# Second attention of a four-stage stack: the product of probabilities and values laid out by rows of the array instead of by DVE transposes, with a new order of the work

## The chip, the cores and the metric

The kernel runs on one core of one Trainium2 chip. The time is that of the whole kernel on the device in microseconds, from its first to its last instruction with what the launch adds, and lower is better. The median over the runs is what is compared.

## The reference

64 batches of 256 tokens, 256 wide, pass four residual stages:

```
x = x + tanh(g_xattn[0]) * attention0(layernorm(x), ctx)        # 16 heads of 64
x = x + tanh(g_ffn[0])   * experts0(layernorm(x))               # 8 experts, softmax gate with a threshold
x = x + tanh(g_xattn[1]) * attention1(layernorm(x), ctx, ctx)   # 16 heads of 16
x = x + tanh(g_ffn[1])   * experts1(layernorm(x))               # only 512 tokens, top 2 of 8 experts
```

The context of a batch has 120 rows. The change is in `attention1`, for each batch and each of its 16 heads:

```
qh, kh, vh = (proj(q, wq, bq), proj(k, wk, bk), proj(v, wv, bv))     # 16 heads, 16 wide
scores = jnp.einsum('bhqd,bhkd->bhqk', qh, kh) / np.sqrt(DK)
attn = jax.nn.softmax(scores, axis=-1)
out = jnp.einsum('bhqk,bhkd->bhqd', attn, vh)
```

All is float32; the projections and scores are computed as three matmuls of rounded high and low parts (fp32r), the products with the context and with the probabilities as plain float32 matmuls.

## The kernel before

**The stages.** A loop over the batches keeps five of them in flight. A step's first letter says whose it is: `n` is the next batch (load, layer norm, projections of keys, values and queries of `attention0`, maxima of its scores), `x` the current one (`attention0`: `x_st` scores of four heads, `x_pv` product with the values, `x_mul` division by the sums, `x_hi` split into high and low parts, `x_out` output projection), `p` its gate and context, `y` the batch behind (`y_ffn` experts, `y_k`, `y_v`, `y_q` projections of `attention1`, `y_max` maxima, `y_st` scores and exponentials, `y_pv`, `y_mul`, `y_hi`), and `z` the one behind that (`z_hi`, `z_out`, store). `experts1` runs once, behind the loop.

**The order.** Every engine works in order. The tuple `ORDER` lists all steps of one turn of the loop, and each engine runs those steps of the list that it has code for. So the list fixes at the same time the order on TensorE, VectorE, ScalarE, GpSimd and SyncE. Semaphores hold a step until its inputs are there.

**The ring.** Four PSUM banks `g0` to `g3` form a ring for most products. The steps in `FILLS` take them in turn, in the order of the list; a step fills a bank only when the bank's last user has emptied it (`to_fill`, `full`, `empty`). A turn has 50 fills. Four other banks, `scores`, hold the scores; two of them are also `pv`, the output of `x_pv`, `x_out` and `z_out`.

**What TensorE does for a head pair.** In `attention0` the values of a head stand beside 64 columns of ones, so one matmul gives the weighted sum in rows 0 to 63 and the sum of the probabilities, repeated, in rows 64 to 127. ScalarE inverts those sums as exp(-ln(s)) (`invert`, L595 and L597), and VectorE multiplies the two halves (`normalised`, L1007).

**The second attention before.** The values stand in `vx1` as 32 columns for a head: 16 of the head and 16 of ones. `y_pv` m (m is 0 or 1, eight heads each) is 8 matmuls, each of 120 rows by 32 columns against 256 moving columns. Each goes to one of the four groups of 32 rows of a ring bank, so that four stand side by side in the array. The trace lists each float32 matmul as two records, 16 for a step. The result has a head's 16 values over 16 rows that repeat its sum, and two heads side by side. `y_mul` m on VectorE turns it by a transpose of 32x32 blocks (L1018), inverts the sums (L1020), multiplies (L1022), and transposes back (L1025) into `an`. ScalarE and VectorE then split `an` with a bias (L611, L1122).

`y_st` m on TensorE computes the scores of eight heads into all four banks of `scores`: 32 fp32r matmuls in groups of four, each with 32 rows of the array (L772, L776). ScalarE then makes two exponentials of 1024 columns (L576), named e = 2m and 2m+1, into the two halves of `prob`. The exponential e = 2 waits for `y_pv` 0 to be complete, since it overwrites the half that this reads.

Of the kernel before, what the change touches and what calls it, by code (L numbers as in the profile page):

```python
# [167 lines left out]
def flamingo_stack(nc, x, ctx, gates, wq, wk, wv, wo, bo, gate_b, ew, eb, w1, w1k, w1v, bqkv1, bo1,  # L168
                   router_idx, router_w, gu, gu_b, dn, dn_b, out):
    es = ExitStack()  # L170
    with es:
# [69 lines left out]
        vx1 = sb("vx1", [P, H * P])  # L241
        turned, y_an, y_sums = sb("turned", [P, HR1, S // 32, 32]), sb("y_an", [P, S // 32, HR1, DH1]), sb("y_sums", [P, HR1, S // 32])
# [4 lines left out]
        vx1_rows = vx1[:, 0:2 * H * DH1].rearrange("p (h c) -> p h c", c=2 * DH1)  # L247
# [24 lines left out]
        x_logged = signal("x_logged", NPAIR)  # L272
# [9 lines left out]
        y_scored, y_probs = signal("y_scored", KD), signal("y_probs", QUADS)  # L282
        y_turned, y_attn = signal("y_turned", 4), signal("y_attn", 2)
# [62 lines left out]
        ZEROED, CONST = 10, 13  # L346
# [126 lines left out]
        def _(act):  # L473
# [791 lines left out]
```

## Time and profile before

| | |
|---|---|
| median of 3 runs | 3987.34 us (3984.86 to 3989.64) |
| the profiled execution, its own time | 3989.64 us |
| its span, first to last instruction | 3987.9 us |
| TensorE busy | 3868.0 us, 97% |
| VectorE busy | 2946.5 us, 74% |
| ScalarE busy | 2068.6 us, 52% |
| GpSimd busy | 1065.3 us, 27% |
| moved by DMA | 64.79 MB, 16 GB/s |

The profile is one execution. An engine's busy time is the union of its instructions' durations. Matmuls are pipelined, one starts while the one before it still drains; so what a matmul takes from TensorE is read from start to start in the timeline, not from its duration. A timeline row merges equal instructions that follow one another, and its length reaches to the end of the last.

### The profile page before, as it was taken

What the parts mean: (1) busy time and instruction counts of PE and PEld (TensorE: products, weight loads), DVE (VectorE), ACT (ScalarE), POOL (GpSimd) and SP (SyncE); (2) the same over time, 40 slices, a digit from 0 to 9 for tenths busy, and PEclk for the clock granted to TensorE, in tenths of its full rate; (3) what the DMA queues carried; (4) which work ended last, traced back from release to release, by engine and by line L of the source; (5) the groups of instructions that cost most, each with busy time, mean ns of one, the idle gap of its engine ahead of it and who ended that gap; (6) DMA issues with size and microseconds to landing.
All of it is one profiled execution on the core that took longest, in us unless ns stands there. A gap on an engine that the chain in (4) does not pass through costs nothing.

```text
span 3987.9 us, 90593 instructions
## 1 busy us (share of the span) xinstructions
PE 3868.0 (97%) x30740; PEld 3196.4 (80%) x30740; DVE 2946.5 (74%) x6752; ACT 2068.6 (52%) x3881; POOL 1065.3 (27%) x1301
## 2 busy tenths in 40 slices
PE   5999999999999999999999999999999999999959
PEld 4788888888888888888888888888888888888845
DVE  3777777777777777777777777777777777777756
ACT  4555555555555555555555555555555555555521
POOL 2223222322323322322332232332232233223210
PEclk9999999999999999999999999999999999999979
DMA  2000000000000000000000000000000000000001
GB/s 87 14 16 9 15 14 9 15 14 9 15 14 13 12 15 14 9 15 14 9 15 14 9 15 14 10 15 15 14 9 15 14 9 15 14 9 15 11 28 53
DMA packets 57906, 64.79 MB, mean 16 GB/s; under 512 B 5232, under 2 KB 54672, under 8 KB 57104
## 3 DMA queue, kind: packets, MB, share of 16 engines
q10 hardware_dynamic: 34688, 32.52, 2.6%
q1 hardware_dynamic: 23184, 31.81, 2.3%
q8 instruction: 22, 0.36, 0.0%
q14 instruction: 12, 0.10, 0.0%
HBM read 47.01 MB, written 17.30 MB: 16 GB/s over the span
## 4 chain that ended last, share of the span: by engine, by line
PE 92%; ACT 3%; issue 2%; DVE 2%; DMA 1%; POOL 0%; DVEq 0%; SPq 0%; POOLq 0%; ACTq 0%
PE g L647 29%; PE g L653 16%; PE scores L647 12%; PE scores L789 12%; PE scores L743 6%; PE g L798 3%; PE scores L772 3%; PE g L667 2%; ACT prob L576 2%; PE g L710 2%; PE scores L747 1%; PE g L721 1%; PE g L728 1%; PE g L677 1%; PE scores L776 1%
## 5 line engine op out<-in xcount | busy, mean ns | idle before, releaser
L576 ACT ACTIVATE prob<-scores 120x1024 f32<-120x1024 f32 x512 | 510.6, 1023 | 478.7 <-PE scores L747 329.4
L1112 DVE SCALAR_TENSOR_TENSOR x<-g,lg_w,x 128x256 f32<-128x256 f32 x1024 | 494.7, 483 | 195.4 <-PE g L647 173.1
L456 POOL TENSOR_TENSOR q_lo<-an,q_hi 128x256 fp32r<-128x256 f32 x512 | 369.2, 732 | 772.6 <-ACT q_hi L607 772.6
L789 PE MATMUL scores<-prob,vx 120*128 120x256 f32 x2048 | 548.0, 390 | 3.8 <-DVE an L1007 2.7
L1007 DVE TENSOR_TENSOR an<-scores,inv 64x256 f32<-64x256 f32 x1024 | 423.6, 414 | 126.7 <-ACT inv L597 118.9
L647 PE MATMUL g<-ew_hi,yT_hi 128*128 128x512 f32 x1024 | 462.8, 452 | 0.0
L595 ACT ACTIVATE inv<-scores 64x512 f32<-64x512 f32 x512 | 304.1, 594 | 296.5 <-PE scores L789 288.2
L1051 DVE TENSOR_REDUCE y_nm<-g 128x4 f32<-128x480 f32 x512 | 300.9, 650 | 184.4 <-PE g L721 184.4
L789 PEld LDWEIGHTS scores<-prob,vx 120*128 120x128 f32 x2048 | 358.3, 190 | 70.3 <-ACT prob L576 2.8
L647 PE MATMUL g<-ew_lo,yT_hi 128*128 128x512 f32 x1024 | 405.0, 396 | 0.0
L647 PE MATMUL g<-ew_hi,yT_lo 128*128 128x512 f32 x1024 | 403.4, 394 | 0.0
L442 POOL TENSOR_TENSOR kbd_hi<-k_hi,own_row 128x480 fp32r<-128x480 f32 x64 | 73.9, 1155 | 1048.4 <-DVE k_lo L1037 1048.4
L597 ACT ACTIVATE inv<-inv 64x512 f32<-64x512 f32 x512 | 323.4, 632 | 16.3
L647 PE MATMUL scores<-wo_hi,q_hi 128*128 128x256 f32 x1024 | 325.6, 318 | 1.1 <-DVE an L1007 0.9
L1051 DVE TENSOR_REDUCE x_nm<-g 128x4 f32<-128x480 f32 x512 | 304.1, 645 | 6.1 <-PE g L710 5.0
L647 PE MATMUL g<-xT_hi,wq_hi 128*128 128x256 f32 x1024 | 296.7, 290 | 0.0
L647 PE MATMUL scores<-wo_hi,q_lo 128*128 128x256 f32 x1024 | 288.3, 282 | 0.0
L647 PE MATMUL scores<-wo_lo,q_hi 128*128 128x256 f32 x1024 | 287.1, 280 | 0.0
L647 PE MATMUL g<-xT_lo,wq_hi 128*128 128x256 f32 x1024 | 285.9, 279 | 0.0
L647 PE MATMUL g<-xT_hi,wq_lo 128*128 128x256 f32 x1024 | 285.7, 279 | 0.0
L497 ACT CAST q_hi<-g 128x512 fp32r<-128x512 f32 x256 | 150.2, 587 | 231.4 <-PE g L647 231.4
L449 POOL TENSOR_TENSOR kmx<-kT_hi,half 128x960 fp32r<-128x960 f32 x128 | 228.7, 1787 | 87.7 <-ACT kT_hi L497 87.7
(208 smaller groups left out, 9355.0 us busy)
## 6 DMA issues: line engine op xcount, KB each, us to landing
x_in<-in_x ACTq DMA_DIRECT2D x64, 256.0 KB, 2.7
out<-y_x SPq DMA_DIRECT2D x64, 256.0 KB, 2.1
ctx_in<-in_ctx ACTq DMA_DIRECT2D x128, 120.0 KB, 2.2
wk_s<-in_gu SPq DMA_DIRECT2D x8, 512.0 KB, 3.9
wk_s<-in_wq SPq DMA_DIRECT2D x1, 1024.0 KB, 4.8
wv_s<-in_wo SPq DMA_DIRECT2D x1, 1024.0 KB, 4.8
wk_s<-in_ew SPq DMA_DIRECT2D x1, 1024.0 KB, 5.1
wv_s<-in_ew SPq DMA_DIRECT2D x1, 1024.0 KB, 4.9
```

What stands on the lines that cost most here:

```text
L449: g.tensor_tensor(kmx[:, 4 * c:4 * c + 4, :, :], kT[0][:, 4 * c:4 * c + 4, :].bitcast(F32).unsqueeze(2).broadcast_to([P, 4, 2, NK]), half[ ...
L456: g.tensor_tensor(q[1][:, p, :], an[:, p % 3, :], q[0][:, p, :].bitcast(F32), ALU.subtract).then_inc(x_attn_lo.sem, 1)
L576: a.activation(prob[:, e % 2].rearrange("p o u s -> p (o u s)"), scores[0:NK, banks, :].rearrange("p o c -> p (o c)"), ACT.Exp, scale=scal ...
L595: a.activation(dst, sums, ACT.Ln).then_inc(logged.sem, 1)
L597: a.activation(dst, dst, ACT.Exp, scale=-1.0).then_inc(inverted.sem, 1)
L647: ins = t_.matmul(out_, lhsT[u], rhs[v], start=first and n == 1, stop=last and n == 3 * len(terms))
L653: ins = t_.matmul(out_, lhsT, rhs, start=n == 0, stop=n == len(terms) - 1)
L743: t_.matmul(scores[0:NK, o, cols], keys(rows, p)[a], queries(rows, p)[b], start=a + b == 0, stop=False)
L789: ins = t_.matmul(pv[p % 2][:, o * S:(o + 1) * S], vx[0:NK, 2 * p + o, :], prob[:, p // 2 % 2, o, p % 2, :], start=True, stop=True)
L1007: ins = v.tensor_tensor(dst[64 * o:64 * o + 64, :], pvo[0:64, cols], inv[:, k, cols], ALU.mult)
L1051: ring.has_emptied(v.tensor_reduce(heads, ring.bank(job[1])[:, 0:4 * NK].rearrange("p (h n) -> p h n", h=4), AX_X, ALU.max, negate=True), ...
L1112: ins = v.scalar_tensor_tensor(out=x1[:, t, :], in0=ring.bank(Y_FFN[j])[:, o * D:(o + 1) * D], scalar=lg_w[:, t, 2 * n + o:2 * n + o + 1], ...
```

## The change

Three things change in the kernel; the host code does not.

**The values' layout.** `vx1` is zeroed instead of set to ones. A head of an even slot has its 16 values in the first 16 of its 32 columns and zeros beside them; a head of an odd slot has zeros first and its values in the last 16. `y_v` on ScalarE writes the slots with two copies instead of one. A second table `ones1` (two blocks of 32 columns, with 16 ones in the half of each slot) follows the values.

**The products and the division.** `y_pv` has four steps, e = 0 to 3, one for each exponential, and every step has 8 matmuls of the same size as before (16 records): for each of the two slots, two with values into rows 0 to 63 and two with ones into rows 64 to 127. The second slot accumulates on the first. Two steps share a ring bank, e = 0 and 1 the one, e = 2 and 3 the other. The result has the values of eight heads in rows 0 to 63 and their sums in rows 64 to 127, in the form that `x_pv` has. So `y_mul` becomes `normalised`, two multiplications, and ScalarE gets `invert` at e = 1 and e = 3. The exponential e = 2 now waits for the first product step alone (`y_mixed`), e = 3 for the second.

**The order.** `ORDER` is replaced as a whole. The steps are the same, with `y_pv` 2 and 3 added.

```
-    ("x_st", 0), ("y_k", 0), ("z_hi", 1), ("y_ffn", 0), ("y_v", 0), ("n_load", 0), ("z_out", 0), ("n_stat", 0),
-    ("x_pv", 0), ("x_mul", 0), ("y_ffn", 1), ("n_norm", 0), ("y_ffn", 2), ("x_st", 1), ("x_pv", 1), ("x_mul", 1),
-    ("n_tr", 0), ("x_st", 2), ("x_pv", 2), ("y_ffn", 3), ("y_ffn", 4), ("x_mul", 2), ("x_hi", 0), ("x_hi", 1),
...
-    ("x_out", 1), ("x_out", 2), ("y_max", 1), ("x_out", 3), ("p_stat", 0), ("y_maxt", 0), ("n_q", 0), ("n_q", 1),
-    ("p_norm", 0), ("n_q", 2), ("y_maxt", 1), ("n_q", 3), ("p_tr2", 0), ("n_max", 0), ("y_st", 0), ("n_max", 1),
-    ("p_gate", 0), ("n_max", 2), ("n_maxt", 0), ("p_lg", 0), ("y_st", 1), ("y_mul", 0), ("y_pv", 0), ("n_v", 1),
-    ("n_max", 3), ("p_wt", 0), ("y_pv", 1), ("n_maxt", 1), ("p_ctx", 0), ("p_eb", 0), ("y_mul", 1), ("n_res", 0),
-    ("y_hi", 0),
+    ("x_st", 0), ("n_load", 0), ("z_hi", 1), ("n_stat", 0), ("y_ffn", 0), ("y_k", 0), ("y_ffn", 1), ("y_v", 0),
+    ("z_out", 0), ("x_st", 1), ("x_pv", 0), ("x_mul", 0), ("y_ffn", 2), ("x_pv", 1), ("n_norm", 0), ("y_ffn", 3),
+    ("x_st", 2), ("x_pv", 2), ("x_mul", 1), ("x_hi", 0), ("x_mul", 2), ("x_hi", 1), ("y_ffn", 4), ("x_pv", 3),
...
+    ("x_out", 1), ("x_out", 2), ("y_max", 1), ("x_out", 3), ("n_res", 0), ("p_stat", 0), ("y_maxt", 0), ("n_q", 0),
+    ("n_q", 1), ("y_maxt", 1), ("p_norm", 0), ("n_q", 2), ("n_max", 0), ("n_q", 3), ("p_tr2", 0), ("y_st", 0),
+    ("n_max", 1), ("n_max", 2), ("p_gate", 0), ("n_max", 3), ("n_maxt", 0), ("p_lg", 0), ("y_st", 1), ("n_maxt", 1),
+    ("y_pv", 0), ("y_pv", 1), ("y_mul", 0), ("p_wt", 0), ("y_pv", 2), ("y_pv", 3), ("n_v", 1), ("p_eb", 0),
+    ("y_mul", 1), ("y_hi", 0), ("p_ctx", 0),
...
             def y_v(i, _):
                 ring.full(act, i, Y_V)
-                ring.has_emptied(a.copy(vx1_rows[0:NK, :, 0:DH1],
-                                        ring.bank(Y_V)[0:NK, 0:D].rearrange("p (h d) -> p h d", d=DH1)), Y_V)
+                v_rows = ring.bank(Y_V)[0:NK, 0:D].rearrange("p (j s d) -> p j s d", s=2, d=DH1)
+                for slot in range(2):
+                    last = a.copy(vx1_rows[0:NK, :, slot, DH1 * slot:DH1 * (slot + 1)], v_rows[:, :, slot, :])
+                ring.has_emptied(last, Y_V)
...
                 for e in (2 * m, 2 * m + 1):
                     if e == 2:
+                        y_mixed.wait(act, i, 1)
+                    elif e == 3:
                         ring.full(act, i, Y_PV[0])
                     exp(e, slice(e % 2 * 2, e % 2 * 2 + 2), SCALE1, y_probs)
...
+            def y_pv(i, e):
+                if e % 2 == 1:
+                    m = e // 2
+                    ring.full(act, i, Y_PV[m])
+                    invert(ring.bank(Y_PV[m])[64:128, :], inv[:, m, :], y_logged, y_recip, i, m + 1)
...
-            def y_pv(i, m):
-                y_probs.wait(pe, i, 2 * m + 2)
-                ring.to_fill(pe, i, Y_PV[m], Y_V)
+            def y_pv(i, e):
+                job, half = Y_PV[e // 2], e % 2
+                y_probs.wait(pe, i, e + 1)
+                if half == 0:
+                    ring.to_fill(pe, i, job, Y_V)
                 for h in range(HR1):
-                    for j in range(ROWS4):
-                        ins = t_.matmul(ring.bank(Y_PV[m])[32 * j:32 * j + 32, h * S:(h + 1) * S],
-                                        vx1_rows[0:NK, HPM * m + HR1 * j + h, :], prob[:, j // 2, j % 2, h, :],
-                                        start=True, stop=True)
-                ring.has_filled(ins, Y_PV[m])
+                    for row, weights in ((0, lambda o: vx1_rows[0:NK, 2 * e + o, h, :]),
+                                         (64, lambda o: ones1[0:NK, h, :])):
+                        for o in range(2):
+                            at = row + 32 * o
+                            ins = t_.matmul(ring.bank(job)[at:at + 32, half * S:(half + 1) * S], weights(o),
+                                            prob[:, half, o, h, :], start=h == 0, stop=h == HR1 - 1)
+                if half == 0:
+                    ins.then_inc(y_mixed.sem, 1)
+                else:
+                    ring.has_filled(ins, job)
...
             def y_mul(i, m):
-                ring.full(dve, i, Y_PV[m])
-                ring.has_emptied(v.transpose(turned[:].rearrange("p h b c -> p (h b c)"), ring.bank(Y_PV[m])[:]), Y_PV[m])
...
-                v.transpose(an[:, m, :], y_an[:].rearrange("p b h d -> p (b h d)")).then_inc(y_attn.sem, 1)
+                y_recip.wait(dve, i, m + 1)
+                ring.has_emptied(normalised(ring.bank(Y_PV[m]), m, an[:, m, :]), Y_PV[m])
```

## Rows read from the trace of the kernel before

**Rows 1.** The page: busy time of the engines

```profile
PE 3868.0 (97%) x30740; PEld 3196.4 (80%) x30740; DVE 2946.5 (74%) x6752; ACT 2068.6 (52%) x3881; POOL 1065.3 (27%) x1301
```

**Rows 2.** Busy time in one turn of the loop and in one stretch of it

```profile
core 0: us, PE busy (x) PEld busy (x) DVE busy (x) ACT busy (x) POOL busy (x), PEclk, DMA share, GB/s
1871.09:1930.05 58.96, 58.68 (x477) 48.90 (x477) 44.66 (x104) 31.90 (x60) 16.52 (x20) 1.00 0.04 13
1925.31:1937.26 11.95, 11.67 (x138) 7.90 (x137) 9.99 (x26) 7.45 (x14) 0.00 (x0) 1.00 0.00 0
```

**Rows 3.** The page: the chain that ended last, by engine

```profile
PE 92%; ACT 3%; issue 2%; DVE 2%; DMA 1%; POOL 0%; DVEq 0%; SPq 0%; POOLq 0%; ACTq 0%
```

**Rows 4.** Timeline of TensorE: start us, us, then line, operation, out<-in, shapes, count

```profile
1928.80 0.28 PE L647 MATMUL g<-yT_lo,gate_hi 128*128 128x256 f32 x1
1929.16 0.72 PE L710 MATMUL g<-kmx,q_hi 128*128 128x240 f32 x4
1929.91 0.30 PE L728 MATMUL g<-ident,x_nm 128*128 128x128 f32 x1
...
1931.22 0.28 PE L772 MATMUL scores<-q_lo,kbd_hi 32*120 32x256 f32 x4
1931.33 0.28 PE L776 MATMUL scores<-y_nmT,ident_y 32*120 32x256 f32 x4
1931.55 1.07 PE L798 MATMUL g<-prob,vx 120*32 120x256 f32 x16
1932.55 1.98 PE L653 MATMUL g<-wv_s,ctxT 128*120 128x512 f32 x4
1933.96 1.01 PE L710 MATMUL g<-kmx,q_hi 128*128 128x240 f32 x4
1934.81 0.38 PE L842 MATMUL g<-ident,lg_w 128*128 128x128 f32 x2
1935.20 1.07 PE L798 MATMUL g<-prob,vx 120*32 120x256 f32 x16
1936.43 0.30 PE L728 MATMUL g<-ident,x_nm 128*128 128x128 f32 x1 [0.15 <-issue]
```

**Rows 5.** Durations of the product step over the whole trace: min/median/max ns

```profile
L798 PE MATMUL g<-prob,vx x2048: 376/379/636, 162.7 to 3868.9; 120*32 120x256 f32 x187
```

**Rows 6.** Groups of VectorE and ScalarE: count | busy us, mean ns | idle before

```profile
L1018 DVE STREAM_TRANSPOSE turned<-g 128x512 f32<-128x512 f32 x128 | 90.5, 707 | 11.2 <-PE g L798 11.2
L1025 DVE STREAM_TRANSPOSE an<-y_an 128x256 f32<-128x256 f32 x128 | 57.0, 445 | 4.4
L1022 DVE TENSOR_TENSOR y_an<-turned,y_sums 128x256 f32<-128x256 f32 x128 | 54.4, 425 | 4.4
L1020 DVE RECIPROCAL y_sums<-turned 128x16 f32<-128x16 f32 x128 | 32.4, 253 | 4.4
...
L1007 DVE TENSOR_TENSOR an<-scores,inv 64x256 f32<-64x256 f32 x1024 | 423.6, 414 | 126.7 <-ACT inv L597 118.9 <-POOL q_lo L456 0.9
...
L595 ACT ACTIVATE inv<-scores 64x512 f32<-64x512 f32 x512 | 304.1, 594 | 296.5 <-PE scores L789 288.2
L597 ACT ACTIVATE inv<-inv 64x512 f32<-64x512 f32 x512 | 323.4, 632 | 16.3
L549 ACT COPY vx<-g 120x256 f32<-120x256 f32 x64 | 23.8, 373 | 80.5 <-PE g L653 80.5
```

**Rows 7.** Timeline of VectorE and ScalarE around the product steps

```profile
1927.33 3.58 DVE L1051 TENSOR_REDUCE x_nm<-g 128x4 f32<-128x480 f32 x6
1930.83 0.17 DVE L1072 TENSOR_REDUCE lg_n<-g 128x2 f32<-128x16 f32 x1
...
1932.99 0.23 DVE L1093 SCALAR_TENSOR_TENSOR lg_w<-lg_w,tg,lg_n 128x16 f32<-128x16 f32 x1
...
1932.68 1.94 ACT L576 ACTIVATE prob<-scores 120x1024 f32<-120x1024 f32 x2 [1.23 <-PE g L798]
```

**Rows 8.** DMA issues: KB each, median us from issue to landing

```profile
x_in<-in_x ACTq DMA_DIRECT2D x64, 256.0 KB, 2.7
```

More of the change, by code:

```diff
@@ L50 @@
 ORDER = (
-    ("x_st", 0), ("y_k", 0), ("z_hi", 1), ("y_ffn", 0), ("y_v", 0), ("n_load", 0), ("z_out", 0), ("n_stat", 0),
-    ("x_pv", 0), ("x_mul", 0), ("y_ffn", 1), ("n_norm", 0), ("y_ffn", 2), ("x_st", 1), ("x_pv", 1), ("x_mul", 1),
-    ("n_tr", 0), ("x_st", 2), ("x_pv", 2), ("y_ffn", 3), ("y_ffn", 4), ("x_mul", 2), ("x_hi", 0), ("x_hi", 1),
-    ("x_pv", 3), ("x_mul", 3), ("y_ffn", 5), ("x_pv", 4), ("y_ffn", 6), ("n_ctx", 0), ("x_hi", 2), ("y_ffn", 7),
-    ("y_stat3", 0), ("x_mul", 4), ("x_st", 3), ("x_hi", 3), ("x_pv", 5), ("y_norm3", 0), ("x_mul", 5), ("p_load", 0),
@@ L56 @@
-    ("n_k", 0), ("x_hi", 4), ("x_pv", 6), ("y_tr3", 0), ("n_k", 1), ("x_hi", 5), ("x_mul", 6), ("x_pv", 7),
-    ("x_mul", 7), ("y_q", 0), ("x_hi", 6), ("x_hi", 7), ("n_v", 0), ("y_res", 0), ("x_out", 0), ("y_max", 0),
-    ("x_out", 1), ("x_out", 2), ("y_max", 1), ("x_out", 3), ("p_stat", 0), ("y_maxt", 0), ("n_q", 0), ("n_q", 1),
-    ("p_norm", 0), ("n_q", 2), ("y_maxt", 1), ("n_q", 3), ("p_tr2", 0), ("n_max", 0), ("y_st", 0), ("n_max", 1),
-    ("p_gate", 0), ("n_max", 2), ("n_maxt", 0), ("p_lg", 0), ("y_st", 1), ("y_mul", 0), ("y_pv", 0), ("n_v", 1),
@@ L61 @@
-    ("n_max", 3), ("p_wt", 0), ("y_pv", 1), ("n_maxt", 1), ("p_ctx", 0), ("p_eb", 0), ("y_mul", 1), ("n_res", 0),
-    ("y_hi", 0),
+    ("x_st", 0), ("n_load", 0), ("z_hi", 1), ("n_stat", 0), ("y_ffn", 0), ("y_k", 0), ("y_ffn", 1), ("y_v", 0),
+    ("z_out", 0), ("x_st", 1), ("x_pv", 0), ("x_mul", 0), ("y_ffn", 2), ("x_pv", 1), ("n_norm", 0), ("y_ffn", 3),
+    ("x_st", 2), ("x_pv", 2), ("x_mul", 1), ("x_hi", 0), ("x_mul", 2), ("x_hi", 1), ("y_ffn", 4), ("x_pv", 3),
+    ("y_ffn", 5), ("x_mul", 3), ("x_hi", 2), ("x_pv", 4), ("x_mul", 4), ("x_hi", 3), ("x_hi", 4), ("y_ffn", 6),
@@ new lines @@
+    ("x_pv", 5), ("y_ffn", 7), ("y_stat3", 0), ("n_ctx", 0), ("n_tr", 0), ("x_st", 3), ("y_norm3", 0), ("x_mul", 5),
+    ("n_k", 0), ("x_pv", 6), ("y_tr3", 0), ("p_load", 0), ("x_hi", 5), ("n_k", 1), ("x_pv", 7), ("x_mul", 6),
+    ("x_hi", 6), ("x_mul", 7), ("y_q", 0), ("x_hi", 7), ("n_v", 0), ("y_res", 0), ("x_out", 0), ("y_max", 0),
+    ("x_out", 1), ("x_out", 2), ("y_max", 1), ("x_out", 3), ("n_res", 0), ("p_stat", 0), ("y_maxt", 0), ("n_q", 0),
+    ("n_q", 1), ("y_maxt", 1), ("p_norm", 0), ("n_q", 2), ("n_max", 0), ("n_q", 3), ("p_tr2", 0), ("y_st", 0),
@@ L75, in ring_jobs @@
             each = {"n_max": 2, "y_max": ROWS4}.get(name, 1)
-            jobs += [(name, each * k + o) for o in range(each)]
+            jobs += [(name, each * k + o) for o in range(each) if name != "y_pv" or k % 2 == 0]
     return jobs
@@ L93 @@
     "n_ctx", "n_tr", "p_tr2", "p_gate", "p_lg", "p_ctx", "p_wt", "p_eb", "y_k", "y_v", "y_tr3", "y_q"))
-Y_PV = [("y_pv", m) for m in range(KD)]
+Y_PV = [("y_pv", 0), ("y_pv", 2)]
 Y_FFN, Y_MAX, Y_MAXT = ([(name, j) for j in range(n)] for name, n in (("y_ffn", 8), ("y_max", 8), ("y_maxt", 2)))
@@ L240, in flamingo_stack @@
         kbd1 = pair("kbd1", [P, KD, HR1, NK])
-        vx1 = sb("vx1", [P, H * P])
-        turned, y_an, y_sums = sb("turned", [P, HR1, S // 32, 32]), sb("y_an", [P, S // 32, HR1, DH1]), sb("y_sums", [P, HR1, S // 32])
+        VX1 = H * P + 4 * DH1 + P
+        vx1 = sb("vx1", [P, VX1])
         y_nm, y_nmT = sb("y_nm", [P, T, P]), sb("y_nmT", [P, S], F32R)
@@ L245, in flamingo_stack @@
         eb_s = y_x3[:, 0, :]
-        vx1_rows = vx1[:, 0:2 * H * DH1].rearrange("p (h c) -> p h c", c=2 * DH1)
+        vx1_rows = vx1[:, 0:2 * H * DH1].rearrange("p (j s c) -> p j s c", s=2, c=2 * DH1)
+        ones1 = vx1[:, 2 * H * DH1:2 * H * DH1 + 4 * DH1].rearrange("p (s c) -> p s c", s=2)
         g_banks = [pb(f"g{n}") for n in range(NG)]
@@ L271, in flamingo_stack @@
                                       signal("x_mixed", NPAIR))
-        x_logged = signal("x_logged", NPAIR)
+        x_logged, y_logged = signal("x_logged", NPAIR), signal("y_logged", 2)
         x_recip, x_attn = signal("x_recip", NPAIR), signal("x_attn", NPAIR)
@@ L281, in flamingo_stack @@
         y_acc = signal("y_acc", NE)
-        y_scored, y_probs = signal("y_scored", KD), signal("y_probs", QUADS)
-        y_turned, y_attn = signal("y_turned", 4), signal("y_attn", 2)
+        y_scored, y_probs, y_mixed = signal("y_scored", KD), signal("y_probs", QUADS), signal("y_mixed", KD)
+        y_recip = signal("y_recip", 2)
         y_attn_hi, y_attn_lo = signal("y_attn_hi", 2), signal("y_attn_lo", 2)
@@ L345, in flamingo_stack @@
         SMALL = 16 * 11
-        ZEROED, CONST = 10, 13
+        ZEROED, CONST = 10, 15
         SET_UP = 6
@@ L395, in _ @@
             g = nc.gpsimd
-            for tile, value in ((ident, 0.0), (own_head, 1.0), (x_nm, 0.0), (y_nm, 0.0), (neg_half, -0.5), (eps, EPS), (y_x3, 0.0), (vx1, 1.0)):
+            for tile, value in ((ident, 0.0), (own_head, 1.0), (x_nm, 0.0), (y_nm, 0.0), (neg_half, -0.5), (eps, EPS), (y_x3, 0.0), (vx1, 0.0)):
                 g.memset(tile[:], value).then_inc(const_done, 1)
@@ L548, in y_v @@
                 ring.full(act, i, Y_V)
-                ring.has_emptied(a.copy(vx1_rows[0:NK, :, 0:DH1],
-                                        ring.bank(Y_V)[0:NK, 0:D].rearrange("p (h d) -> p h d", d=DH1)), Y_V)
+                v_rows = ring.bank(Y_V)[0:NK, 0:D].rearrange("p (j s d) -> p j s d", s=2, d=DH1)
+                for slot in range(2):
+                    last = a.copy(vx1_rows[0:NK, :, slot, DH1 * slot:DH1 * (slot + 1)], v_rows[:, :, slot, :])
+                ring.has_emptied(last, Y_V)
             def y_gate(i, _):
@@ L609, in y_attn_split @@
             def y_attn_split(i, m):
-                y_attn.wait(act, i, m + 1)
+                ring.empty(act, i, Y_PV[m])
                 a.activation(q1[0][:, m, :], an[:, m, :], ACT.Identity,
@@ L617, in _ @@
                       "x_st": x_st, "y_st": y_st,
-                      "x_pv": x_pv, "x_hi": x_attn_split, "y_hi": y_attn_split, "z_hi": y_attn_split})
+                      "x_pv": x_pv, "y_pv": y_pv, "x_hi": x_attn_split, "y_hi": y_attn_split, "z_hi": y_attn_split})
             for k in range(KD):
```

7 lines of the change are left out of this document (1 added, 6 removed).

## The prediction

> **What bounds the kernel now.** I read the page's busy times first. TensorE is busy 97% of the span, VectorE 74%, ScalarE 52% and GpSimd 27% [rows 1]. Then the chain that ended last: 92% of it lies on TensorE, 3% on ScalarE, 2% on VectorE [rows 3]. A total of busy time can hide a loop in which the engines take turns, so I cut out one turn of the loop. It lasts 58.96 us, and TensorE is busy for 58.68 of them, at a granted clock of 1.00; VectorE has 44.66, ScalarE 31.90, GpSimd 16.52 [rows 2]. So in a turn TensorE is visibly idle for 0.28 us, and the 64 batches take 64 x 58.96 = 3773 us of the 3987.9; the rest is set-up, the first and last turns' fill and drain, and the experts behind the loop.
>
> The durations overlap, so I then read TensorE from start to start, which shows waits that the busy time covers. A fp32r group of 256 columns starts 0.11 us behind the one before it (1931.22 to 1931.33) [rows 4]. Measured by that, the stretch around the change holds a few short waits in each turn: 0.36 us from the last gate matmul to the maxima behind it, where 0.12 would do (0.24 lost); 0.75 us for four matmuls of maxima that need about 0.55 (0.20 lost); 0.39 us from `p_wt` to the second product step, where two matmuls of 0.11 and a change of tile form of 0.10 make 0.32 (0.07 lost); and 1.23 us for the second product step where the first took 1.00 (0.23 lost) [rows 4]. Together that is some 0.75 us in a turn, or 48 us in all. It is the most that a better order can give back here. Elsewhere in the turn I found matmuls that follow each other without a gap. The reader is to see from this that work added to TensorE is paid in full, and work taken from VectorE or added to ScalarE only changes those 0.75 us.
>
> **Product steps on TensorE.** Before, a turn has two steps of 8 matmuls (16 records, four side by side): 4 groups of records each. The 16 records last 1.07 us, and one record lasts 0.38 [rows 4, 5], so a group follows a group after (1.07 - 0.38 or 0.40) / 3 = 0.22 us. Start to start with the next full-width matmul the step takes 1.00 us [rows 4]. After, a turn has four steps of 8 matmuls, of the same 120 rows, 32 columns and 256 moving columns. They still go to four different row groups of the bank, so I take them to run four at a time as those before do. That half of them multiply ones or zeros gives nothing back, since a matmul's time is in its moving columns. Added: 2 steps x 4 groups x 0.22 = 1.76 us in a turn. The cause is plain in the layout: before, one matmul gave values and sums of a head at once; after, values and sums are separate matmuls.
>
> Bounds for that term. Below: entry and exit may take 0.15 of the step's 1.00, which leaves 0.21 for a group, 1.70 in all. Above: two matmuls that read the same moving columns might not run beside each other as four with four different slices do; then they go two by two, a step has 8 groups, and a turn has 4 x 8 = 32 of them against 8 before: 24 x 0.22 = 5.3 us. No row shows such a pair, and a shared slice asks for less and not for more, so I keep 1.76.
>
> The first rows show four records within one 0.22 us step, thus fully side by side [rows 4, 5]. The Trainium skill (TensorE: Matmul & The Clock Gate, Measured speedup vs the span model) gives 3.07 times for four packed matmuls instead of four. By it a group would be 0.22 x 4 / 3.07 = 0.29 us and the term 2.3 us, an estimate from that page; the measured 0.22 decides, since this stream is deep enough to hide the entry of each group.
>
> **Changes of tile form.** Between the scores of `y_st` 1 (32 rows of the array) and the first product step 0.22 us pass instead of 0.11 [rows 4], so a change of form costs 0.10. Leaving a product step costs 1.00 - 4 x 0.22 = 0.12. I went through both lists for TensorE's steps: before there are 19 such changes in a turn, after there are 20, because `y_st` 1 and `y_pv` 0 were neighbours and now `n_maxt` 1 stands between them, while the four product steps form two pairs. One change more, with both neighbours full-width where one was not before, costs between 0.10 and 0.25; I take 0.20. The Trainium skill (TensorEngine Tiling (Array Packing), Key Properties) says that changing the tiling mode drains the engine; by that alone two adjoining blocks of different form pay once and separated ones twice, and the rows agree with their 0.10.
>
> **VectorE.** `y_mul` loses 707 + 253 + 425 + 445 ns and gains 2 x 414 ns [rows 6]: 1.83 minus 0.83, 1.0 us for each m, with the small gaps between dependent steps about 1.1, so 2.2 us in a turn of 44.66 busy. It lies beside TensorE's work. It can only take part of the 0.75 us.
>
> **ScalarE.** Two inversions, each 594 + 632 ns [rows 6], 2.5 us, and a second small copy in `y_v` in place of one of 373 ns, about 0.2 us. That makes 34.6 us in a turn of 61: hidden in total. What is late next must be looked at in the sequence. Behind the first inversion on ScalarE stand `p_wt`'s copies, the second inversion, `n_v` 1's copy, `y_hi` 0 and `p_ctx`. For the first of them wait VectorE's `p_wt` and with it TensorE's `p_eb`.
>
> **Walk through the stretch, with rows' durations.** Before, the stretch from `p_tr2` to `x_st` 0 of the next turn lasts 11.95 us, and VectorE is busy for 9.99 of it [rows 2]. After, `n_max` 0 stands ahead of it (four matmuls and a short wait for the splits of `n_q` 0 and 1, about 0.6). The bound in the middle is VectorE: from the maxima 0 on it has 8 reductions of 0.60 to 0.65 (six take 3.58), two splits of about the length of a reduction, and the gate's chain of 2.4 us (1930.83 to 1933.22) [rows 7], about 9 us, and its ring banks hold back `n_max` 1 to 3 for a few tenths each, as in the kernel before. But TensorE needs `p_wt` (the gate) only behind `y_st` 1, `n_maxt` 1 and two product steps, so its own work over this stretch is about 9 us too. Exponential 2 starts when product step 0 is done and takes 1.0 (two take 1.94 [rows 7]); step 1 and `p_wt` cover 1.2 of that. Exponential 3 is done 2.1 us after product step 0; step 1, `p_wt` and step 2 cover 2.1. So step 3 waits between 0 and 0.2. `p_eb` needs the ring bank that `y_mul` 0 empties: exponentials 2.0, inversion 1.2, `y_mul` 0.85, and the copy of the maxima and the split of `p_wt` (small casts, 0.7 to 0.8 together by estimate) put it 4.9 us after product step 0; steps 1 to 3, `p_wt` and `n_v` 1 on TensorE put it at 4.9 too: 0 to 0.2 again. Summed, the stretch with `n_max` 0 comes to 0.6 + 13.6 = 14.2 us against 11.95, 2.2 us more. The waits that go and those that come nearly cancel.
>
> **The moves elsewhere.** `n_res` on GpSimd is now ahead of the statistics' square root rather than behind it; it starts when `x_out` is done, runs beside the statistics on VectorE, and hardly delays the root. GpSimd is busy for 16.52 us of the turn [rows 2]. `n_load` is early, and VectorE's `n_stat` waits in front of `y_ffn` 0 for the transfer, 2.7 us from its issue [rows 8]: VectorE is late by some 2 us for `y_ffn` 0, but the next fill of that bank is four fills on (`y_ffn` 2), with `z_out`, `x_st` 1 and `x_pv` 0 ahead of it. `x_st`, `x_pv` and their inversions keep at least one `y_ffn` or key step between them and their users. I cost all of this at nothing; if that cover were gone it would be the 2 us of VectorE in each turn. SyncE's store and both loads stay small beside a turn of 61 us.
>
> **The sum.** In a turn 1.76 + 0.20 = 1.96; the walk says 2.2. I take 2.05, x 64 = 131 us. The profiled execution took 3989.64 by its own time, so 4121; the median of the runs shown lies 2.3 below it, so 4118. Where the fill and the drain have their own waits (the last batches run alone) the change costs a few us either way, which the range holds.
>
> **The rivals.**
> *The order wins back the short waits.* VectorE has 2.2 us less, TensorE 2 us more, so all 0.75 us go: 1.96 - 0.75 = 1.2 in a turn, 77 us, 4065. For it: the lost time before stands exactly where the order was changed, and VectorE is what held those steps. Against it: the reductions and the gate's chain are not shorter. 0.13.
> *A new wait.* The chain exponential, product step, exponential, product step, inversion, `y_mul`, `p_eb` has no slack in the walk. If ScalarE comes 1 us later to it than I count, it shows in full at `y_pv` 3 or `p_eb`: 3.0 in a turn, 192 us, 4180. For it: ScalarE has 2.5 us more right there. Against it: only 0.2 us came out. 0.11.
> *Faster.* VectorE is what really paces the turn, through the ring banks. Then its 2.2 us less would shorten the turn, and TensorE's additions would fall into its waits: 58.96 - 2.2 = 56.8, 141 us, 3848. It decides only from the point where more than 1.96 us of a turn are waits of TensorE; the rows show 0.28 idle and 0.75 covered. 0.03 for faster, 0.01 for a draw in which it just pays.
> *The product matmuls go two by two* because two share their moving data: 5.3 + 0.2 in a turn, 352 us, 4340. 0.02.
>
> **How the numbers follow.** Likeliest, as summed: 0.70, between 4090 and 4150. Below it down to 4065 with 0.13, above it to 4180 with 0.11. The range 4065 to 4165 leaves out faster, the draw, the two by two case and most of the new wait. 0.2% of this time (8 us) is about what a measurement can tell from no change: faster 0.03, same 0.01, slower 0.96.
>
> **What would show it.** The trace after: `y_pv` with 4096 records instead of 2048, four within 0.22 us; a turn of 61.0 us, with TensorE idle for some tenths; VectorE near 42.5 us in it, ScalarE near 34.6; granted clock 1.00 as before. Wrong would be a turn at or under 60.2 (waits won back), waits of over 0.5 us at L798's successor for ScalarE's `prob` or at `p_eb` (the new wait), or groups of product records 0.43 apart.

## The result and the profile after

| | before | after |
|---|---|---|
| median | 3987.83 us (3984.86 to 3989.64, 4 runs) | 4108.42 us (4107.78 to 4108.96, 4 runs) |
| ratio to before, 95% interval | | 1.0303 (1.0285 to 1.0321) |
| span of the profiled execution | 3987.9 us | 4107.3 us |
| TensorE, VectorE, ScalarE busy | 3868.0, 2946.5, 2068.6 us | 3985.3, 2786.6, 2242.6 us |

The kernel became 3.0% slower, 120.6 us, where 4118 was forecast. In the page of the changed kernel, the line of busy times answers to [rows 1], and the chain by engine to [rows 3]:

```profile
PE 3985.3 (97%) x32788; PEld 3282.9 (80%) x32788; DVE 2786.6 (68%) x6496; ACT 2242.6 (55%) x4201; POOL 1061.3 (26%) x1303
...
PE 94%; DVE 3%; issue 1%; ACT 1%; DMA 1%; POOL 0%; DVEq 0%; SPq 0%; POOLq 0%; ACTq 0%
```

TensorE has 2048 records and 117 us of busy time more, VectorE 160 us less, ScalarE 174 us more. One turn of the loop of the changed kernel, which answers to the first stretch of [rows 2]:

```profile
core 0: us, PE busy (x) PEld busy (x) DVE busy (x) ACT busy (x) POOL busy (x), PEclk, DMA share, GB/s
1927.14:1988.00 60.86, 60.51 (x510) 50.31 (x510) 42.19 (x100) 34.63 (x65) 16.46 (x20) 1.00 0.04 13
```

60.86 minus 58.96 is 1.90 us in a turn, and 64 turns make 121.6 us: the whole difference is in the loop. The timeline of TensorE in that stretch, which answers to [rows 4]:

```profile
1920.41 0.71 PE L723 MATMUL g<-kmx,q_hi 128*128 128x240 f32 x4
1920.96 0.28 PE L660 MATMUL g<-xT_hi,wq_hi 128*128 128x256 f32 x1
...
1922.38 0.60 PE L680 MATMUL g<-ident,xn 128*128 128x128 f32 x4
...
1926.41 0.72 PE L723 MATMUL g<-kmx,q_hi 128*128 128x240 f32 x4
1926.98 0.33 PE L741 MATMUL g<-ident,x_nm 128*128 128x128 f32 x1
...
1928.85 1.93 PE L816 MATMUL g<-prob,vx 120*32 120x256 f32 x32
1930.72 0.44 PE L862 MATMUL g<-ident,lg_w 128*128 128x128 f32 x2
1931.31 1.93 PE L816 MATMUL g<-prob,vx 120*32 120x256 f32 x32 [0.16 <-issue]
1933.18 1.98 PE L666 MATMUL g<-wv_s,ctxT 128*120 128x512 f32 x4
1934.81 0.59 PE L868 MATMUL g<-eb,wT 128*128 128x256 f32 x2
1935.23 0.37 PE L690 MATMUL g<-ident,ctx_in 120*128 120x120 f32 x2
1935.59 0.38 PE L756 MATMUL scores<-q_hi,kT_hi 64*120 64x256 f32 x2
```

ScalarE's exponentials e = 2 and 3 in the same turn:

```profile
1930.05 1.94 ACT L581 ACTIVATE prob<-scores 120x1024 f32<-120x1024 f32 x2 [1.35 <-PE g L816]
```

A pair of product steps with its 32 records takes 1.87 us from start to start (1928.85 to 1930.72, 1931.31 to 1933.18) where one step of 16 took 1.00 [rows 4]. One pair more than one step is therefore 0.87 us for four groups, 0.217 for a group. The pairs are 3.74 us in a turn; the two steps before were 1.00 and 1.23, of which 0.23 was a wait. A wait is still there: 0.59 us from `p_wt` (L862) to the second pair where 0.32 would do. From `n_v` 1 to `p_eb` it takes 1.63 us (1933.18 to 1934.81), where `n_v` 1 had 1.41 to its successor in [rows 4], but this is no lost time: from `n_v` 1 to the step behind `p_eb` it takes 2.05 us (to 1935.23), and 2.06 in the kernel with the product matmuls twice (below), where `p_eb` started after 1.42. The wait of `n_maxt` 0 that [rows 4] shows is nearly gone (0.75 us for the four matmuls of maxima before it then, 0.57 now, 1926.41 to 1926.98).

The stretch of which the prediction walked through the steps, `p_tr2` to `x_st` 0 with `n_max` 0, lasts 13.21 us (1922.38 to 1935.59) and 0.55 (1920.41 to 1920.96), 13.76 in all. That is 1.81 us more than the 11.95 before; the other 0.09 of the 1.90 lies elsewhere in the turn.

### The profile page after: what moved, and what is told of

It reads as the page before. It is cut to its first block, busy times and chain, and to the rows that moved or that the text cites. A ratio compares the mean times of both kernels' runs of the same rounds, so it can differ in the third digit from the quotient of the medians.

```text
span 4107.3 us, 95418 instructions
## 1 busy us (share of the span) xinstructions
PE 3985.3 (97%) x32788; PEld 3282.9 (80%) x32788; DVE 2786.6 (68%) x6496; ACT 2242.6 (55%) x4201; POOL 1061.3 (26%) x1303
## 4 chain that ended last, share of the span: by engine, by line
PE 94%; DVE 3%; issue 1%; ACT 1%; DMA 1%; POOL 0%; DVEq 0%; SPq 0%; POOLq 0%; ACTq 0%
PE g L660 29%; PE g L666 16%; PE scores L660 12%; PE scores L802 11%; PE g L816 6%; PE scores L756 6%; PE scores L785 3%; PE g L723 3%; DVE x_nm L1064 2%; PE g L680 2%; PE scores L760 1%; PE g L734 1%; PE scores L789 1%; PE g L741 1%; PE g L690 1%
## 5 line engine op out<-in xcount | busy, mean ns | idle before, releaser
L660 PE MATMUL g<-ew_hi,yT_hi 128*128 128x512 f32 x1024 | 488.6, 477 | 0.6 <-DVE x L1117 0.6
L802 PEld LDWEIGHTS scores<-prob,vx 120*128 120x128 f32 x2048 | 367.0, 189 | 72.5 <-issue 3.7
L604 ACT ACTIVATE inv<-inv 64x512 f32<-64x512 f32 x640 | 404.0, 631 | 20.3
L417 POOL TENSOR_TENSOR x_rstd<-x_mv,eps 128x2 f32<-128x2 f32 x64 | 12.5, 195 | 1366.3 <-DVE x_mv L981 1366.3
L578 ACT CAST y_nmT<-g 128x128 fp32r<-128x128 f32 x128 | 34.4, 269 | 414.3 <-PE g L746 414.3
```

Source lines behind the costliest of these rows:

```text
L604: a.activation(dst, dst, ACT.Exp, scale=-1.0).then_inc(inverted.sem, 1)
L660: ins = t_.matmul(out_, lhsT[u], rhs[v], start=first and n == 1, stop=last and n == 3 * len(terms))
L802: ins = t_.matmul(pv[p % 2][:, o * S:(o + 1) * S], vx[0:NK, 2 * p + o, :], prob[:, p // 2 % 2, o, p % 2, :], start=True, stop=True)
```

## The experiments

Each was run in rounds with the kernel before on the same chip (medians of before: 3989.5, 3990.1 and 3989.6 us in the three groups). A turn is the mean distance of `p_lg` (L835 before) to that of the next batch, read over the middle of the trace.

| kernel | median us | ratio, 95% | a turn, us |
|---|---|---|---|
| new layout, order of before | 4218.85 | 1.0575 (1.0557 to 1.0592) | 62.57 |
| old layout, new order | 4140.24 | 1.0383 (1.0366 to 1.0401) | 61.45 |
| before, `y_pv` 1 last | 4051.22 | 1.0153 (1.0136 to 1.0170) | 59.89 |
| before, more VectorE work | 4194.00 | 1.0513 (1.0496 to 1.0531) | 62.25 |
| after, product matmuls twice | 4303.94 | 1.0790 (1.0772 to 1.0808) | 64.00 |
| after, `n_v` 1 between | 4118.70 | 1.0322 (1.0305 to 1.0339) | 61.03 |
| new layout, old order, `n_maxt` 1 moved | 4182.07 | 1.0481 (1.0463 to 1.0498) | 62.00 |
| after, e = 2 waits for the bank | 4160.23 | 1.0424 (1.0407 to 1.0442) | 61.66 |
| before, less VectorE work | 3977.23 | 0.9969 (0.9958 to 0.9980) | 58.80 |
| before, `n_max` 3 first | 3986.26 | 0.9990 (0.9980 to 0.9999) | 58.93 |
| before, `n_max` 3 and `p_ctx` first | 4006.64 | 1.0041 (1.0027 to 1.0055) | 59.24 |
| before, `p_ctx` first | 3992.90 | 1.0018 (1.0000 to 1.0037) | 59.02 |

**The two halves of the change by themselves.** The first kernel takes the layout and leaves the order:

```
     ("p_gate", 0), ("n_max", 2), ("n_maxt", 0), ("p_lg", 0), ("y_st", 1),
-    ("y_mul", 0), ("y_pv", 0), ("n_v", 1),
-    ("n_max", 3), ("p_wt", 0), ("y_pv", 1), ("n_maxt", 1), ("p_ctx", 0), ("p_eb", 0),
+    ("y_pv", 0), ("y_pv", 1), ("y_mul", 0), ("n_v", 1),
+    ("n_max", 3), ("p_wt", 0), ("y_pv", 2), ("y_pv", 3), ("n_maxt", 1), ("p_ctx", 0), ("p_eb", 0),
```

> The new layout of the values and y_pv, y_mul with the order of before; the steps y_pv 0 and 1 stand where y_pv 0 was, 2 and 3 where y_pv 1 was. Theory (TensorE's added columns are the whole cost): 8 more groups of 0.22 us in a turn, 1.73 to 1.76 us, no added change of tile form, so 3988 + 111 to 116 = 4099 to 4104, a turn of about 60.75 us. Rival (the new order hides waits that the new layout would bring): this kernel is clearly slower than the changed kernel's 4108, 4140 or more, with waits of TensorE for ScalarE's prob before the product steps.

It measured 4219, 110 us above the changed kernel: the rival held, though the waits stand elsewhere than it said. TensorE's timeline in that kernel:

```profile
1985.01 0.44 PE L862 MATMUL g<-ident,lg_w 128*128 128x128 f32 x2 [1.07 <-DVE an L1027]
...
1988.97 0.38 PE L756 MATMUL scores<-q_hi,kT_hi 64*120 64x256 f32 x2 [0.96 <-ACT x_nmT L574]
```

And ScalarE and VectorE in the same stretch:

```profile
1980.85 1.94 ACT L581 ACTIVATE prob<-scores 120x1024 f32<-120x1024 f32 x2 [1.27 <-PE g L816]
1982.81 0.59 ACT L602 ACTIVATE inv<-g 64x512 f32<-64x512 f32 x1
1983.44 0.63 ACT L604 ACTIVATE inv<-inv 64x512 f32<-64x512 f32 x1
...
1988.00 0.63 ACT L604 ACTIVATE inv<-inv 64x512 f32<-64x512 f32 x1
1988.65 0.27 ACT L574 CAST x_nmT<-g 128x128 fp32r<-128x128 f32 x1
...
1984.10 0.85 DVE L1027 TENSOR_TENSOR an<-g,inv 64x256 f32<-64x256 f32 x2 [2.76 <-ACT inv L604]
```

Two waits of a microsecond, and the reader can follow each to its cause. In this order `y_pv` 0 and `p_wt` use the same ring bank, and `p_wt` comes four fills later. Before, VectorE's first transpose emptied the bank (0.71 us). Now it is emptied only when two exponentials (1.94), the inversion (0.59 and 0.63) and two multiplications (0.85) are through, at 1984.95, and `p_wt` starts at 1985.01. And `x_st` 0 needs the copy of the maxima (L574), which stands on ScalarE behind the second inversion. So the inversion is a link in two chains that TensorE waits for.

The second kernel is the kernel before with the new `ORDER` (its `y_pv` 0 and 1 where the pairs stand).

> The kernel before with the order of the changed kernel, its product steps y_pv 0 and 1 where the pairs of steps stand. Theory: one more change of tile form in a turn (0.1 to 0.2 us) and waits that cancel, 3988 to 4005. Rival (the order wins back the short waits of 0.75 us in a turn): 3945 to 3960, and then the new layout alone would have cost more than the columns say.

It measured 4140, outside both expectations. TensorE's timeline in it, then VectorE's and ScalarE's:

```profile
1946.71 1.07 PE L798 MATMUL g<-prob,vx 120*32 120x256 f32 x16
1948.46 0.43 PE L842 MATMUL g<-ident,lg_w 128*128 128x128 f32 x2 [0.68 <-DVE lg_w L1093]
1950.03 1.07 PE L798 MATMUL g<-prob,vx 120*32 120x256 f32 x16 [1.13 <-ACT x_nmT L569]
```

```profile
1948.10 0.24 DVE L1093 SCALAR_TENSOR_TENSOR lg_w<-lg_w,tg,lg_n 128x16 f32<-128x16 f32 x1
...
1947.85 1.94 ACT L576 ACTIVATE prob<-scores 120x1024 f32<-120x1024 f32 x2 [1.29 <-PE g L798]
```

`p_wt` follows one step of 1.0 us instead of a pair of 1.9, and so meets the gate's chain before its last link is done (1948.34). The second product step needs both exponentials of the second half, which end at 1949.79. The row names the copy L569, which had started at 1949.67; by the end of the exponentials I read it as them. The two waits, 0.68 and 1.13 us, are about the 1.84 us by which most turns of this kernel are longer (60.80 us); the rest of its mean turn of 61.45 is the clock's (last section). So each order belongs to its layout: old with old 3989.5, old with new 4140, new with old 4219, new with new 4108.

**What a ScalarE step's place costs.** In the first kernel of above one step is moved:

```
-("y_pv", 2), ("y_pv", 3), ("n_maxt", 1),
+("y_pv", 2), ("n_maxt", 1), ("y_pv", 3),
```

> The new layout in the order of before with n_maxt 1 moved between y_pv 2 and y_pv 3, so that ScalarE copies the maxima before it inverts the sums of y_pv 3 (in new_layout_old_order x_st 0 waited a microsecond for that copy). Theory (the place of one ScalarE step behind the inversion costs 1.0 us in a turn): 0.8 us less after the added changes of tile form, 4219 - 51 = 4168. Rival (the wait moves to n_maxt 1, which is now nearer to the reductions of n_max 3): 4200 to 4225.

It gave back 37 us, 0.57 us in a turn, of the 51 expected; the mean turn fell from 62.57 to 62.00. The wait of `x_st` 0 is gone from the trace, the one at `p_wt` (L862) is where it was:

```profile
PE g L862 <- DVE an L1027: 69.8, 63, 3.5
```

(us in total, times, longest; it was 69.7 in 63 times without the move.)

**The handover from product to exponential.**

```
-                        y_mixed.wait(act, i, 1)
-                    elif e == 3:
                         ring.full(act, i, Y_PV[0])
```

> The changed kernel with the exponential e = 2 waiting for both product steps of the first bank, as before the change, and not for the first alone. Theory (the chain exponential, product, exponential is as tight as the walk said): e = 2 starts 0.9 us later and y_pv 2 and 3 wait for it, 0.7 to 0.9 us in a turn, 4153 to 4166. Rival (the product steps have slack there): 4108 to 4120.

4160, 52 us more, 0.81 us in a turn: as the theory had it. The wait stands at the second pair of product steps, with its cause in the row:

```profile
1955.05 0.44 PE L860 MATMUL g<-ident,lg_w 128*128 128x128 f32 x2
1956.44 1.93 PE L814 MATMUL g<-prob,vx 120*32 120x256 f32 x32 [0.96 <-ACT prob L581]
```

**Whether TensorE's columns are paid in full.** All matmuls of `y_pv` are issued twice (`for _ in range(2):` around the loop over `h`).

> The changed kernel with every matmul of y_pv issued a second time (the same products written again, so the result stays): 16 more groups of four in a turn. Theory (columns added to TensorE are paid in full): 16 x 0.216 = 3.46 us in a turn, x 64 = 221 us on 4108, 4330, a turn of 64.3 us. Rival (they fall into waits for ScalarE and VectorE around the product steps): at most 3.0 us in a turn, 4300 or less.

4304, between the two expectations: 195.5 us for 16 more groups, 3.14 us in a turn (64.00 against 60.86) where the groups alone are 16 x 0.217 = 3.47. TensorE's timeline has the pairs at 3.59 us instead of 1.87, and the gap behind `p_wt` back at 0.37 where it was 0.59:

```profile
2021.11 3.66 PE L817 MATMUL g<-prob,vx 120*32 120x256 f32 x64
2024.70 0.44 PE L863 MATMUL g<-ident,lg_w 128*128 128x128 f32 x2
2025.07 3.66 PE L817 MATMUL g<-prob,vx 120*32 120x256 f32 x64
2028.66 1.98 PE L666 MATMUL g<-wv_s,ctxT 128*120 128x512 f32 x4
...
2030.72 0.37 PE L690 MATMUL g<-ident,ctx_in 120*128 120x120 f32 x2
```

So some 91% of the added columns are paid. Of the 0.33 us that are not, 0.22 fill the wait behind `p_wt`.

**What VectorE's relief is worth.** In `y_mul` of the kernel before, the reciprocal and the transpose back are left out, and one multiplication of `turned` by itself writes `an`; the second attention's output is not the reference's.

```
+                y_attn.wait(dve, i, m)
...
-                v.reciprocal(y_sums[:], turned[:, :, :, DH1]).then_inc(y_turned.sem, 1)
...
-                v.transpose(an[:, m, :], y_an[:].rearrange("p b h d -> p (b h d)")).then_inc(y_attn.sem, 1)
+                v.tensor_tensor(an[:, m, :].rearrange("p (b h d) -> p h b d", h=HR1, d=DH1), turned[:, :, :, 0:DH1],
+                                turned[:, :, :, DH1:2 * DH1], ALU.mult).then_inc(y_attn.sem, 1)
```

> The kernel before with a shorter y_mul: the reciprocal and the transpose back are left out, and one multiplication writes an directly (values that are not the reference's). VectorE has 1.5 us less in a turn, TensorE's work and the order are those of before. Theory (relief of VectorE alone can give back part of the short waits, at most 0.75 us in a turn): 0.1 to 0.4 us less, 3962 to 3984. Rival (VectorE is only cover): 3986 to 3994. Rival (VectorE paces the turn): 1.5 x 64 = 96 us less, 3894.

3977, 12 us less, 0.16 us in a turn (58.80 against 58.96): the theory's lower part. VectorE's busy time fell by 75.0 us (2946.5 to 2871.5), 1.2 us in a turn and not the 1.5 reckoned. The gap behind the second product step fell from 1.23 us [rows 4] to 1.04:

```profile
1871.05 1.07 PE L798 MATMUL g<-prob,vx 120*32 120x256 f32 x16
1872.09 0.30 PE L728 MATMUL g<-ident,x_nm 128*128 128x128 f32 x1
```

The opposite edit adds five multiplications to a spare tile in each `y_mul`.

> The kernel before with five more multiplications of 128x256 in each y_mul on VectorE, written to a spare tile: 10 x 0.43 = 4.3 us more VectorE work in a turn, about twice what the change takes away. Theory (VectorE is cover): within 0 to 1.5 us in a turn, 3988 to 4080, as some of it falls on the stretch whose ring banks VectorE empties. Rival (VectorE paces the turn, so that relief of it is worth its full size): 64 x 4.3 = 275 us more, 4260.

4194, 204 us more. The 4.3 us were reckoned from single durations. In the trace the multiplications overlap, and VectorE's busy time rose by 216.6 us, 3.4 us in a turn:

```profile
PE 3932.6 (94%) x30740; PEld 3242.3 (77%) x30740; DVE 3163.1 (75%) x7392; ACT 2071.8 (49%) x3881; POOL 1065.0 (25%) x1301
```

So of VectorE work added here 94% was paid. That is far above the theory's range and near the rival's full size, though only in this direction: taking work away gave back 12 us of 75. VectorE has next to no room ahead of the places where TensorE needs it, although it is idle for 14 us of a turn before. There are two such places, `n_maxt` 1, which waits for the maxima, and `z_out`, which waits for the split of `an` behind `y_mul` 1. TensorE loses 1.5 to 1.7 us at each. The rows (us in total, times, longest) count only what was idle time of TensorE:

```profile
PE g L729 <- DVE x_nm L1055: 116.6, 64, 1.9
...
PE scores L648 <- DVE q_lo L1126: 36.6, 35, 5.1
```

**Moves in the order of the kernel before.** `y_pv` 1 went to the end of the list, beside `x_st` 0:

```
-    ("n_max", 3), ("p_wt", 0), ("y_pv", 1), ("n_maxt", 1), ("p_ctx", 0), ("p_eb", 0), ("y_mul", 1), ("n_res", 0),
+    ("n_max", 3), ("p_wt", 0), ("n_maxt", 1), ("p_ctx", 0), ("p_eb", 0), ("y_pv", 1), ("y_mul", 1), ("n_res", 0),
```

> The kernel before with only y_pv 1 moved, to the end of the list beside x_st 0, so that a turn has 18 changes of tile form instead of 19 and no full-width matmul waits behind a product step. Theory (a change of form costs 0.1 us on leaving and about 0.1 on the first matmul behind it): 0.2 us less in a turn and up to 0.23 of wait, so 3988 - 13 to 27 = 3961 to 3975. Rival (the later product step delays y_mul 1 and with it z_out): 3995 to 4050.

It was 62 us slower, just past the far end of the rival's range and for another cause than the rival named. The step leaves at once for `x_st` 0 (1.00 us from start to start), but it had covered VectorE's last reductions, and now `n_maxt` 1 waits for them:

```profile
1905.33 0.38 PE L842 MATMUL g<-ident,lg_w 128*128 128x128 f32 x2
1906.74 0.32 PE L728 MATMUL g<-ident,x_nm 128*128 128x128 f32 x1 [1.03 <-DVE x_nm L1051]
```

Then an attempt at the 0.23 us that `n_maxt` 1 waits in the kernel before: `n_max` 3 stands right behind `y_pv` 0, and `y_mul` 0 and `n_v` 1 behind it.

> The kernel before with n_max 3 moved ahead of y_mul 0 and n_v 1, so that VectorE reduces the last maxima before it turns the product, and n_maxt 1 does not wait for them (1.23 us instead of 1.00 behind y_pv 1). Theory: 0.2 to 0.3 us less in a turn, 3970 to 3977. Rival (p_wt now waits for the bank of y_pv 0, which y_mul 0 empties later): 3988 to 4020.

3986.3, ratio 0.9990 (0.9980 to 0.9999), within what counts as no change and outside both expectations. The wait behind `y_pv` 1 is gone, and as much came back at `n_v` 1:

```profile
1871.97 0.71 PE L710 MATMUL g<-kmx,q_hi 128*128 128x240 f32 x4
...
1874.47 0.44 PE L842 MATMUL g<-ident,lg_w 128*128 128x128 f32 x2
1874.84 1.07 PE L798 MATMUL g<-prob,vx 120*32 120x256 f32 x16
1875.84 0.33 PE L728 MATMUL g<-ident,x_nm 128*128 128x128 f32 x1
```

From `n_max` 3 or `n_v` 1, whichever is first, to `p_wt` it takes 2.50 us (1871.97 to 1874.47) against 2.26 before (1932.55 to 1934.81 [rows 4]); behind `y_pv` 1 it takes 1.00 against 1.23. The next two put `p_ctx` ahead of `n_maxt` 1, with the last edit and without it:

> As old_max_first, and p_ctx stands ahead of n_maxt 1. Theory: p_ctx's transposes cover what is left of the wait, within 3 us of old_max_first. Rival (x_st 0 then waits for ScalarE's copy of the maxima): 3990 or more.

> The kernel before with n_maxt 1 moved behind p_ctx only. Theory: the two transposes of p_ctx (0.18 us) cover most of the 0.23 us that n_maxt 1 waits, 3976 to 3984. Rival (the copy of the maxima on ScalarE comes later and x_st 0 waits for it instead): 3990 to 4010.

4006.6 and 3992.9: slower by 17 us, and by 3 us, which hardly differs from nothing (ratio 1.0000 to 1.0037). In the first of them `x_st` 0 waits for the copy of the maxima, which comes later on ScalarE, as its rival said:

```profile
1889.83 0.38 PE L743 MATMUL scores<-q_hi,kT_hi 64*120 64x256 f32 x2 [0.28 <-ACT x_nmT L569]
```

**A move in the changed kernel.**

```
-    ("p_wt", 0), ("y_pv", 2), ("y_pv", 3), ("n_v", 1), ("p_eb", 0),
+    ("p_wt", 0), ("n_v", 1), ("y_pv", 2), ("y_pv", 3), ("p_eb", 0),
```

> The changed kernel with n_v 1 moved between p_wt and y_pv 2. Theory (y_pv 2 waits a quarter of a microsecond for the exponential and p_eb another 0.2 for the bank of y_pv 0; the 1.7 us of n_v 1 cover the first, the later p_eb keeps its distance to y_mul 0): 0.25 to 0.45 us less in a turn, 4080 to 4092. Rival (the later product steps delay the inversion, y_mul 1 and the scores' exponential of the next turn on ScalarE): 4108 to 4150.

4118.7, 10 us slower, in the rival's direction. The moved steps gain and lose nothing: from `p_wt` to `x_st` 0 it takes 4.86 us (1937.22 to 1942.08), and 4.87 in the changed kernel. What is longer is the time from `n_max` 3 to `n_maxt` 0, 0.78 us (1932.70 to 1933.48) against 0.57, which is the whole difference in a turn (61.03 against 60.86). What holds the maxima back there, the runs don't separate.

```profile
1932.70 0.72 PE L723 MATMUL g<-kmx,q_hi 128*128 128x240 f32 x4
1933.48 0.30 PE L741 MATMUL g<-ident,x_nm 128*128 128x128 f32 x1
...
1937.22 0.44 PE L862 MATMUL g<-ident,lg_w 128*128 128x128 f32 x2
...
1942.08 0.38 PE L756 MATMUL scores<-q_hi,kT_hi 64*120 64x256 f32 x2
```

No kernel of these beats the kernel before by more than a measurement can tell and computes the reference.

## Why the prediction came out

**Added columns, 1.76 us in a turn: right.** Eight groups at 0.217 are 1.73 us. They run four records at a time although two of four share their moving data; the case of two by two is refuted by the pairs of 1.87 us.

**Change of tile form, 0.20: fits, not measured alone.** The turn grew by 1.90, and 1.90 - 1.73 leaves 0.17 for the added change and all differences of waits together. The count of such changes, 19 before and 20 after, is that of the traces. The kernel that was to measure a change of form by itself (`y_pv` 1 last) showed a lost cover instead.

**The waits nearly cancel: right for this order in size, not in place.** The walk said 14.2 us for the stretch, 2.2 more; 13.76 and 1.81 were measured. It is the term that was too large, and its 13.6 us are not added up from rows in the prediction. The sum took 2.05, between the walk and the count of columns, where 1.90 came: that the error was only 10 us in all owes something to this middle. The walk gave 0 to 0.2 us at `y_pv` 3 and at `p_eb`. The trace has 0.27 us one step earlier, at `y_pv` 2, and nothing at `p_eb`. The walk started the exponential e = 2 as soon as TensorE is through with `y_pv` 0, whose four groups take 0.87 us, and let `y_pv` 1 and `p_wt` cover it; it starts 1.20 us behind the start of `y_pv` 0 (1928.85 to 1930.05), and half of the 1.94 us of both exponentials ends it at about 1931.0. By then `p_wt`, two matmuls of 0.11 from 1930.72 on, has left TensorE free, and `y_pv` 2 starts at 1931.31. That `y_pv` 2 waits for this exponential is shown by the kernel in which it comes later: the gap behind `p_wt` grew by 0.80 us.

**VectorE's relief, worth at most part of 0.75 us: right.** VectorE lost 2.5 us in a turn (44.66 to 42.19), where 2.2 was reckoned, and the turn did not fall by it. In the kernel before, 1.2 us less brought 0.16 us. The case that it paces the turn is refuted in that direction. But more VectorE work is not free: 3.4 us more cost 3.2.

**The moves elsewhere at nothing: right.** Outside the stretch the turn grew by 0.09 us in all.

**"Work taken from VectorE or added to ScalarE only changes those 0.75 us": wrong for ScalarE.** That was the step that failed. It measured what an order is worth by the waits of the kernel before, and an order must be valued by the waits that it avoids in the kernel that it is for. With the new layout the order of before costs 110 us, 1.7 us in a turn. The prediction had the mechanism among its rivals, as a new wait of 1 us at `y_pv` 3 or `p_eb` (4180). Without the new order it would have come, at `p_wt` and `x_st` 0, twice. The number survived since the walk followed the order that was really there, step by step.

**ScalarE, hidden in total: right as a total, and too weak as an argument.** Its 2.5 us are 4% of a turn in an engine with room for 26 us, and ScalarE came to the 34.6 us forecast. But their place decides: moving one cast of 0.27 us ahead of one inversion was worth 0.57 us, and the exponential's earlier start 0.81.

## What to carry to other kernels

On an engine that is full, count what an edit adds to it by the start-to-start time of the same instructions: that gave the added columns here as 1.76 us where 1.73 came. Where two unlike steps follow each other, a late start alone is no lost time; look at the step behind as well. Work moved between engines that are not full should then be followed by its place in the chains and by when it frees a buffer, not by their busy share: from a VectorE that was busy for 76% of the turn, 1.2 us less gave 0.16 and 3.4 us more cost 3.2. And a layout and an order that was laid out around it are one thing: old and new mixed either way were slower than both pairs, by 32 to 229 us.

## What the runs showed of the hardware

The trace of the old layout in the new order has turns of two lengths, and the longer hold a short fall of TensorE's granted clock. Two turns that follow one another, and the stretch of the fall:

```profile
core 0: us, PE busy (x) PEld busy (x) DVE busy (x) ACT busy (x) POOL busy (x), PEclk, DMA share, GB/s
2005.82:2066.62 60.80, 58.80 (x477) 49.19 (x477) 43.98 (x104) 31.99 (x60) 16.48 (x20) 1.00 0.04 13
2066.62:2129.09 62.47, 60.47 (x478) 49.81 (x478) 44.00 (x104) 32.00 (x60) 16.49 (x20) 0.97 0.04 12
2071.90:2075.30 3.40, 3.40 (x19) 1.38 (x12) 0.41 (x1) 0.28 (x1) 0.00 (x0) 0.50 0.00 0
```

In 3.4 us the granted clock is 0.50, the lower of its two levels (1.2 and not 2.4 GHz), and that turn is 1.67 us longer. Just before the fall TensorE had been idle for 0.67 us ahead of `p_wt` and for 1.14 us ahead of the second product step, which already ran into it:

```profile
2071.65 1.77 PE L798 MATMUL g<-prob,vx 120*32 120x256 f32 x16 [1.14 <-ACT x_nmT L569]
```

It had the same two waits, 0.68 and 1.13 us, in turns without a fall. Leaving out the first and the last turn of the loop, 26 of 61 turns hold such a fall and last 62.37 us in the mean, the others 60.80: some 41 us of the 151 by which this kernel is slower. In the kernel with more VectorE work 39 of 61 turns hold a fall, but last 62.32 us against 62.11, some 8 us of its 204 in all. There the falls come 8 to 10 us behind `p_lg`, in the part of the turn in which `x_st` 0 and the steps up to `z_out` stand and TensorE then waits for VectorE anyway. In the same 61 turns the changed kernel and the kernel with the late exponential (a wait of 0.96 us) have none, nor has the new layout in the old order, whose waits of 1.07 and 0.96 us stand further apart. So a wait of TensorE can cost more than its length, and not in every turn; what decides between the turns the runs don't show.
